# Query projection of a linear-attention layer moved from the front of a graph kernel into its edge loop

## The chip, the cores and the metric

The kernel runs on one core of one Trainium2 chip. Its time is the device time of one execution in microseconds (us); the figure for a version is the median of its runs. All profile times are of one profiled execution, counted from the start of its span.

The core has five engines that run their own instruction queues in order and meet at semaphores: TensorE (PE in the profile, its weight loads PEld), VectorE (DVE), ScalarE (ACT), GpSimd (POOL) and SyncE (SP), which only issues transfers.

## The reference, cut to what matters

The program is two layers of a graph network with 3125 nodes, 256 features and 50000 edges sorted by destination. The change touches the first layer, in which the normalised features go through a graph attention (8 heads) and a linear attention, whose results are added.

```python
# graph attention, over the edges
h = (xn @ W0.T).reshape(n, 8, 32)
logits = leaky_relu(a_s[src] + a_d[dst], 0.2)
alpha = softmax of logits over the edges with the same dst
out1 = elu(segment_sum(alpha[:, :, None] * h[src], dst) + b0)
# linear attention ("mixing layer"), x = rmsnorm(xn)
q, k, v = split(x @ w_qkv)
q = elu(q) + 1;  k = elu(k) + 1
kv = einsum('bnhd,bnhm->bhdm', k, v)
z = 1 / (einsum('bnhd,bhd->bnh', q, k.sum(1)) + 1e-6)
out = einsum('bnhd,bhdm,bnh->bnhm', q, kv, z) @ w_out + b_out
```

So `elu(q) + 1` is `exp(min(q, 0)) + max(q, 0)`. The state `kv` needs all nodes' keys and values; a node's result needs only its own query and `kv`.

## The kernel before, in words

`attention` holds all of this. Nodes lie in T = 26 tiles of 128, edges in 416 tiles of 128. The work has two stages.

**The front.** After the norms (`normal`, `turned`, `projected`), the projected rows go to a table in DRAM, `htab`. Then a loop over u = 0 to 12 handles two node tiles a step. TensorE: `key_values` of both tiles into `bank[t % 2]`, `queries(u)` of both tiles (eight matmuls in float32) into `bank[2 + u % 2]`, and `state` of the two tiles before, which adds keys times values into `psM`, bank 7. ScalarE takes each apart: `key_parts` (Exp, Relu, and a copy of the values), `query_parts` (Exp and Relu into `eq` and `rq`, which lie in the memory of `hot`). VectorE puts them together: `keys` and `queries`, min with 1 and add; the finished queries overwrite the transposed features in `QT`, which nobody needs any more. In between VectorE does `tables` (u = 3) and `node_tables` (u = 4, with the clearing of the accumulator `acc`), and from u = 8 to 11 all engines prepare block 0 of the edges.

**The edge loop.** NB = 26 blocks of 16 edge tiles, one `turn` each. In turn b the engines work on two blocks: they add up block b and prepare block e = b + 1. GpSimd gathers each edge tile's source rows from `htab` with one indirect transfer (L598), 16 to a block, into `rows`, which has room for U = 3 blocks; for block b it waits with `acc_full` until the first sums of block b - 3 are done, group by group. TensorE: `scales`, `terms(e)` (the turned source logits), four `node_terms`, `sums` (a matmul of one-hot times weighted rows, L1309), and one node tile of the linear attention: `numerators(b)`, `heads_turned(b)`, `out(b)`, all in `psM`. VectorE adds each sum into `acc` (L815), weighs rows (L821), computes the softmax maxima and logits, and for the linear attention `heads`, `heads_out` and, in the next turn, `mixed`, whose result overwrites the tile's queries in `QT`. ScalarE makes the one-hots (`onehot`, `onehotT`), the copies `terms` (L1137), `tops` and `heads_turned`, and the Exp in `weights`. A turn has four sections of four edge tiles; the order in each engine's queue is written out by hand in its `turn`.

ScalarE ends the front by waiting for all queries, since its one-hots write where `eq` and `rq` lie:

```python
act.wait_ge(q_ready, T2)
act.wait_ge(tables_set, 1)
weights(0)
```

TensorE's part of a turn before, without the work on block e:

```python
sums(b, 0); numerators(b)
sums(b, 1, (0, 1)); sums(b, 1, (2, 3)); heads_turned(b)
sums(b, 2, (0, 1)); sums(b, 2, (2, 3)); out(b)
sums(b, 3)
```

Of the kernel before, what the change touches and what calls it, by code (L numbers as in the profile page):

```python
# [10 lines left out]
P = 128  # L11
N = 3125
D = 256
# [483 lines left out]
def attention(nc, I, K, htab, dtab, ctab, jtab):  # L497
# [6 lines left out]
    T2 = T // 2  # L504
# [3 lines left out]
    with ExitStack() as ctx:  # L508
# [40 lines left out]
        flat_hot = hot[:, :, :, :].rearrange("p g k n -> p (g k n)")  # L549
        eq, rq = piece(flat_hot, 0, 2, 512), piece(flat_hot, 1024, 2, 512)  # L550
        flat_w = wqkv[:, :, :].rearrange("p c n -> p (c n)")
        o, oT, xn, junk = (flat_w[:, j * D:(j + 1) * D] for j in range(4))
        psA, psX, psM = bank[0:4], bank[6], bank[7]
# [23 lines left out]
        with nc.Block() as block:  # L577
# [61 lines left out]
            def _(dve):  # L639
# [152 lines left out]

                def queries(u):
                    dve.wait_ge(q_parts, u + 1)
                    nc.vector.scalar_tensor_tensor(QT[:, u, :, :, :].rearrange("p c r n -> p (c r n)"), eq[:, u % 2, :], 1.0, rq[:, u % 2, :],
                                                   ALU.min, ALU.add).then_inc(q_ready, 1)

# [144 lines left out]
                def turn(b):  # L942
# [28 lines left out]
                    add(b * BK + 3, ns_[3])  # L971
                    heads(b)
                    weigh(b, 2)
                    heads_out()
                    ns_ = tiles(b, 1)
# [4 lines left out]
                    if ahead:  # L980
                        from_left(e)
                    add(b * BK + 6, ns_[2])
                    if ahead:
# [4 lines left out]
                    ns_ = tiles(b, 2)  # L988
                    add(b * BK + 8, ns_[0])
                    if ahead:  # L990
                        node_sums(e, 1)
                        maxima(e)
                    add(b * BK + 9, ns_[1])
# [41 lines left out]
                for u in range(T2):  # L1035
                    for t in (2 * u, 2 * u + 1):
                        keys(t)
                    queries(u)
                    if u == TABLES:
# [32 lines left out]
            def _(act):  # L1072
# [31 lines left out]

                def query_parts(u):
                    act.wait_ge(q_full, u + 1)
                    if u >= 2:
                        act.wait_ge(q_ready, u - 1)
                    nc.scalar.activation(eq[:, u % 2, :], bank[2 + u % 2][:, :], ACT.Exp)
                    nc.scalar.activation(rq[:, u % 2, :], bank[2 + u % 2][:, :], ACT.Relu).then_inc(q_parts, 1)  # L1110

# [51 lines left out]
                def turn(b):  # L1163
                    e, ahead, further = b + 1, b + 1 < NB, b + 2 < NB
                    onehot(GB * b + 2)
                    if b > 0:
                        squared(b - 1)
                    residual(b)
                    if ahead:
                        onehotT(e, 2)  # L1170
                    onehot(GB * b + 3)
                    if ahead:
                        onehotT(e, 3)
                        onehot(GB * e)
                    heads_turned(b)
                    if ahead:
                        tops(e)
                        onehot(GB * e + 1)
                        weights(e)
                    if further:  # L1180
                        terms(b + 2)
                        for g in range(2):
                            onehotT(b + 2, g)
# [8 lines left out]
                for u in range(T2):  # L1192
                    for t in (2 * u, 2 * u + 1):
                        key_parts(t)
                    query_parts(u)
                    if u == BEGIN - 1:
# [7 lines left out]
                    if u == BEGIN + 3:  # L1204
                        tops(0)
                act.wait_ge(q_ready, T2)
                act.wait_ge(tables_set, 1)
# [12 lines left out]
            def _(pe):  # L1220
# [22 lines left out]

                def queries(u):
                    if u >= 2:
                        pe.wait_ge(q_parts, u - 1)
                    for m in range(C):
                        for c in range(C):
                            last = nc.tensor.matmul(bank[2 + u % 2][:, m * D:(m + 1) * D], wqkv[:, c, m * P:(m + 1) * P],
                                                    QT[:, u, c, :, :].rearrange("p r n -> p (r n)"), start=(c == 0), stop=(c == C - 1))  # L1250
                    last.then_inc(q_full, 1)
# [59 lines left out]
                def numerators(m):  # L1311
                    if m > 0:
                        pe.wait_ge(h0_ready, m)
                    for c in range(C):
                        last = nc.tensor.matmul(psM[:, c * KW:(c + 1) * KW], QT[:, m // 2, c, m % 2, :], kvbd[:, c, :], start=True, stop=True)
                    last.then_inc(num_full, 1)
# [14 lines left out]
                def turn(b):  # L1331
# [7 lines left out]
                    sums(b, 0)  # L1339
                    numerators(b)  # L1340
                    if ahead:
# [4 lines left out]
                    sums(b, 1, (2, 3))  # L1346
                    heads_turned(b)
                    if ahead:
                        node_terms(e, 3)
                    sums(b, 2, (0, 1))  # L1350
                    if ahead:
                        segments(e)
                    sums(b, 2, (2, 3))
                    out(b)
                    sums(b, 3)

# [27 lines left out]
                for u in range(T2):  # L1384
                    key_values(2 * u)
                    key_values(2 * u + 1)
                    queries(u)
                    if u > 0:
# [854 lines left out]
```

## Time and profile before

| | us |
|---|---|
| median of 3 runs | 1905.43 |
| range of the runs | 1905.43 to 1909.14 |
| profiled execution | 1909.91 |
| its span, first to last instruction | 1908.0 |
| TensorE matmul, busy in the span | 1408.2 (74%) |
| VectorE | 1107.4 (58%) |
| GpSimd | 992.5 (52%) |
| ScalarE | 920.5 (48%) |
| mean granted TensorE clock | 0.851 of 2.4 GHz |

A busy share over the whole span says little here, since the stages have different limits. The stages that matter are the front's loop (66.9 to 149.2 us) and the edge loop (149.2 to 710.3 us). The granted clock has two levels, 1.0 (2.4 GHz) and 0.5 (1.2 GHz); a number between them is a mean over the stretch.

### The profile page before, as it was taken

The page shows a single profiled execution, that of the slowest core. Times are in us where ns is not written, and L with a number is a line of the kernel's source. Part 1 is how long each engine was busy: PE and PEld are TensorE (multiplying, and loading weights), DVE is VectorE, ACT ScalarE, POOL GpSimd, SP SyncE. Part 2 cuts the span into 40 slices and gives each one's busy share as a digit, 9 for nine tenths or more (in the row PEclk, how much of TensorE's full clock was granted, in tenths as well). Part 3 has the DMA queues.
Part 4 walks back from the last instruction along what each step waited for, and adds up shares of the span by engine and source line. Part 5 has one row for each costly group of instructions (what it writes and reads, how often), then busy time and mean ns, then how long its engine had stood idle before and what let it go on. Part 6 is the DMA issues. An engine that isn't in the chain of part 4 may idle for free. (4 is left out here: it accounts for less than half of the span.)

```text
span 1908.0 us, 22465 instructions
## 1 busy us (share of the span) xinstructions
PE 1408.2 (74%) x5784; PEld 1032.9 (54%) x5784; DVE 1107.4 (58%) x3163; ACT 920.5 (48%) x2173; POOL 992.5 (52%) x967
## 2 busy tenths in 40 slices
PE   4997867767777765999766776776665763899993
PEld 3665545544555434888555555554544553566662
DVE  4458978878888879946833333344443553355441
ACT  2557866667776645654534444343443342233320
POOL 2384777777777700000077777777776044233332
PEclk9998878887778886999878888788787765899996
DMA  3643445544444403010265555555554731333333
GB/s 114 147 130 95 131 133 142 140 131 132 132 132 141 124 21 113 1 37 1 82 193 162 149 163 163 148 162 162 162 153 134 268 119 68 57 60 59 59 58 92
DMA packets 128681, 222.66 MB, mean 117 GB/s; under 512 B 25377, under 2 KB 90149, under 8 KB 128109
## 3 DMA queue, kind: packets, MB, share of 16 engines
q0 software_dynamic: 50656, 125.37, 26.1%
q1 hardware_dynamic: 77900, 95.86, 15.7%
q8 instruction: 50, 0.82, 0.2%
q14 instruction: 75, 0.61, 0.1%
HBM read 168.44 MB, written 55.90 MB: 118 GB/s over the span
## 5 line engine op out<-in xcount | busy, mean ns | idle before, releaser
L147 POOL DMA_INDIRECT ag_rows<-ztab,src_s x416 | 394.5, 948 | 407.0 <-POOLq L485 280.6
L598 POOL DMA_INDIRECT ga_rows<-htab,src_s x416 | 450.6, 1083 | 201.6 <-issue 117.3
L318 PE MATMUL ag_psA<-ag_rows,ag_hot 128*128 128x256 f32 x832 | 260.3, 468 | 184.9 <-issue 133.0
L166 DVE TENSOR_TENSOR second<-second,ag_psA 128x256 f32 x416 | 175.1, 421 | 303.1 <-PE ag_psA L318 222.3
L318 PEld LDWEIGHTS ag_psA<-ag_rows,ag_hot 128*128 128x128 f32 x832 | 186.4, 233 | 246.1 <-issue 188.5
L1309 PE MATMUL ga_bank<-ga_rows,second 128*128 128x273 f32 x832 | 282.2, 472 | 15.1 <-DVE acc L815 14.1
L237 ACT ACTIVATE ag_off<-iota,base 128x128 f32<-128x128 f32 x416 | 132.6, 389 | 262.5 <-PE ag_psA L318 253.3
L1309 PEld LDWEIGHTS ga_bank<-ga_rows,second 128*128 128x128 f32 x832 | 171.4, 226 | 75.1 <-issue 20.0
L815 DVE TENSOR_TENSOR acc<-acc,ga_bank 128x273 f32 x416 | 177.8, 427 | 34.0 <-PE ga_bank L1309 22.4
L383 POOL DMA_INDIRECT otab<-ex_y,ex_rows x56 | 87.5, 1563 | 188.4 <-DMA otab<-ex_y,ex_rows 150.5
L419 ACT ACTIVATE ex_xT<-ex_psX,ex_beta,ex_gamma 128x128 f32<-128x128 f32 x112 | 45.1, 453 | 186.9 <-PE ex_psX L441 186.9
L821 DVE TENSOR_TENSOR ga_rows<-ga_rows 128x512 f32<-128x512 f32 x208 | 132.8, 679 | 0.0
L1117 ACT ACTIVATE second<-iota,base 128x128 f32<-128x128 f32 x416 | 131.3, 387 | 0.0
L467 PE MATMUL ex_psO<-w,ex_hT 128*128 x448 | 109.8, 389 | 9.6 <-DVE ex_hT L401 9.5
L447 PE MATMUL ex_psU<-w,ex_xT 128*128 x224 | 107.3, 602 | 1.0 <-ACT ex_xT L419 1.0
L1817 PE MATMUL mi_psU<-mi_xT,mi_w 128*128 128x256 f32 x416 | 100.2, 396 | 5.8 <-ACT mi_hT L1758 5.0
L1288 PE MATMUL ga_bank<-ga_parts,ga_hotT 128*128 x416 | 53.3, 205 | 62.1 <-ACT ga_hotT L1131 49.4
L1903 POOL DMA_INDIRECT stab<-sp_xs,slot x50 | 48.8, 977 | 88.5 <-DVE slot L1998 74.1
L1830 PE MATMUL mi_psO<-mi_w,mi_hT 128*128 128x256 f32 x416 | 93.3, 382 | 1.7 <-ACT mi_hT L1758 0.6
L467 PEld LDWEIGHTS ex_psO<-w,ex_hT 128*128 128x128 f32 x448 | 81.7, 192 | 23.5 <-issue 13.9
L1817 PEld LDWEIGHTS mi_psU<-mi_xT,mi_w 128*128 128x128 f32 x416 | 78.2, 197 | 25.2 <-ACT mi_hT L1758 10.4
L1830 PEld LDWEIGHTS mi_psO<-mi_w,mi_hT 128*128 128x128 f32 x416 | 78.0, 190 | 14.6 <-ACT mi_hT L1758 4.3
(446 smaller groups left out, 2402.5 us busy)
## 6 DMA issues: line engine op xcount, KB each, us to landing
stab<-ag_blank SPq DMA_DIRECT2D x40, 662.5 KB
ga_rel<-dtab SPq DMA_DIRECT2D x26, 512.0 KB, 4.1
w<-in_f_W SPq DMA_DIRECT2D x2, 4096.0 KB, 20.3
ex_rows<-stab SPq DMA_DIRECT2D x56, 132.5 KB, 2.1
ga_rows<-htab,src_s POOLq DMA_INDIRECT x416
second<-ctab SPq DMA_DIRECT2D x208, 32.0 KB
ag_rows<-ztab,src_s POOLq DMA_INDIRECT x416, 2.8
htab<-acc SPq DMA_DIRECT2D x2, 1716.0 KB, 8.0
```

The source lines that it names most:

```text
L147: nc.gpsimd.indirect_dma_start(out=rows[:, st % R, k, :], out_offset=None, in_=ztab, in_offset=bass.IndirectOffsetOnAxis(ap=K.src_s[:, st ...
L166: nc.vector.tensor_tensor(K.agg[:, bass.ds(n, 1), :], K.agg[:, bass.ds(n, 1), :], psA[a % G][:, 0:D].unsqueeze(1), ALU.add).then_inc(added, 1)
L237: last = nc.scalar.activation(off[:, st % 2, k, :], K.iota[:, 0:P], ACT.Abs, bias=K.base[:, st * G + k:st * G + k + 1])
L318: nc.tensor.matmul(psA[j][:, 0:D], hot[:, st % 2, j, :], rows[:, st % R, j, :], start=True, stop=True).then_inc(acc_full, 1)
L467: last = nc.tensor.matmul(psO[j % 2][:, 0:D], hT[:, j % 2, m * P:(m + 1) * P], flat(w2[:, bass.ds(e[h], 1), m, :]), start=(m == 0), stop=( ...
L598: nc.gpsimd.indirect_dma_start(out=rows[:, b % U, k, 0:TW], out_offset=None, in_=htab, in_offset=bass.IndirectOffsetOnAxis(ap=K.src_s[:, b ...
L815: nc.vector.tensor_tensor(acc[:, bass.ds(n, 1), :], acc[:, bass.ds(n, 1), :], psA[a % G][:, 0:RW].unsqueeze(1), ALU.add).then_inc(added, 1)
L821: nc.vector.tensor_tensor(by, by, r[:, :, D:TW].unsqueeze(3).broadcast_to([P, 2, HEADS, HD]), ALU.mult).then_inc(wrows_ready, 1)
L1117: last = nc.scalar.activation(hot[:, g, k, :], K.iota[:, 0:P], ACT.Abs, bias=K.base[:, q * G + k:q * G + k + 1])
L1309: nc.tensor.matmul(psA[k][:, 0:RW], hot[:, g, k, :], rows[:, b % U, g * G + k, :], start=True, stop=True).then_inc(acc_full, 1)
L1817: last = nc.tensor.matmul(psU[m % 2][:, 0:2 * P], w1[:, c, m * P:(m + 1) * P], xT[:, c, :], start=(c == 0), stop=(c == C - 1))
L1830: last = nc.tensor.matmul(psO[r][:, 0:D], hT[:, m, r * P:(r + 1) * P], w2[:, m, :], start=(m == 0), stop=(m == M - 1))
```

## The change

The query projection of tiles 2 and up leaves the front. Step u = 0 keeps `queries(0, bank[2])`. In every even turn b up to 22 the queries of tiles b + 2 and b + 3 are made: TensorE runs `queries(b // 2 + 1, psM)` after the first section's sums (with the wait for `h0_ready` ahead of it), ScalarE `query_parts` between `onehotT(e, 2)` and `onehot(4b + 3)`, VectorE `queries` after `from_left`. The arithmetic is written otherwise: ScalarE makes `exp(-relu(-q))` in one buffer `qe` in two activations, the second in place, and VectorE adds `max(q, 0)`, read from PSUM. `numerators(b)` moves from the end of section 0 to the end of section 1 and waits for the queries that share `psM`; `heads(b)` and `heads_out` on VectorE move from section 0/1 to section 2, `heads_turned(b)` from section 1 to the end of 2, `out(b)` from the end of section 2 into the middle of 3. On ScalarE `tops(e)` now comes ahead of `heads_turned(b)`. The wait of ScalarE for all queries is gone. `o`, `oT`, `xn` and `junk` move in `wqkv`, so that the query weights stay whole.

```diff
-        eq, rq = piece(flat_hot, 0, 2, 512), piece(flat_hot, 1024, 2, 512)
-        flat_w = wqkv[:, :, :].rearrange("p c n -> p (c n)")
-        o, oT, xn, junk = (flat_w[:, j * D:(j + 1) * D] for j in range(4))
+        qe = sb("qe", [P, 2 * D])
+        o, oT, xn, junk = (wqkv[:, j // 2, (1 + j % 2) * D:(2 + j % 2) * D] for j in range(4))
...
# VectorE
-                def queries(u):
+                def queries(u, ps):
                     dve.wait_ge(q_parts, u + 1)
-                    nc.vector.scalar_tensor_tensor(QT[...], eq[:, u % 2, :], 1.0, rq[:, u % 2, :],
-                                                   ALU.min, ALU.add).then_inc(q_ready, 1)
+                    nc.vector.scalar_tensor_tensor(QT[...], ps[:, :], 0.0, qe[:, :],
+                                                   ALU.max, ALU.add).then_inc(q_ready, 1)
...
-                    heads(b)
                     weigh(b, 2)
-                    heads_out()
...
                     if ahead:
                         from_left(e)
+                    if b % 2 == 0 and b // 2 + 1 < T2:
+                        queries(b // 2 + 1, psM)
                     add(b * BK + 6, ns_[2])
...
                     add(b * BK + 8, ns_[0])
+                    heads(b)
                     if ahead:
                         node_sums(e, 1)
+                    heads_out()
+                    if ahead:
                         maxima(e)
# ScalarE
-                def query_parts(u):
+                def query_parts(u, ps):
                     act.wait_ge(q_full, u + 1)
-                    if u >= 2:
-                        act.wait_ge(q_ready, u - 1)
-                    nc.scalar.activation(eq[:, u % 2, :], bank[2 + u % 2][:, :], ACT.Exp)
-                    nc.scalar.activation(rq[:, u % 2, :], bank[2 + u % 2][:, :], ACT.Relu).then_inc(q_parts, 1)
+                    if u >= 1:
+                        act.wait_ge(q_ready, u)
+                    nc.scalar.activation(qe[:, :], ps[:, :], ACT.Relu, scale=-1.0).then_inc(achain, 1)
+                    settled()
+                    nc.scalar.activation(qe[:, :], qe[:, :], ACT.Exp, scale=-1.0).then_inc(q_parts, 1)
...
                     if ahead:
                         onehotT(e, 2)
+                    if b % 2 == 0 and b // 2 + 1 < T2:
+                        query_parts(b // 2 + 1, psM)
                     onehot(GB * b + 3)
                     if ahead:
                         onehotT(e, 3)
                         onehot(GB * e)
+                        tops(e)
                     heads_turned(b)
                     if ahead:
-                        tops(e)
                         onehot(GB * e + 1)
...
-                act.wait_ge(q_ready, T2)
# TensorE
                 def numerators(m):
                     if m > 0:
                         pe.wait_ge(h0_ready, m)
+                    pe.wait_ge(q_ready, min(m // 2 + 2 - m % 2, T2))
...
                     sums(b, 0)
-                    numerators(b)
+                    if b % 2 == 0 and b // 2 + 1 < T2:
+                        if b > 0:
+                            pe.wait_ge(h0_ready, b)
+                        queries(b // 2 + 1, psM)
...
                     sums(b, 1, (2, 3))
-                    heads_turned(b)
+                    numerators(b)
...
                     sums(b, 2, (2, 3))
+                    heads_turned(b)
+                    sums(b, 3, (0, 1))
                     out(b)
-                    sums(b, 3)
+                    sums(b, 3, (2, 3))
```

In the front's loops of all three engines `queries(u)` and `query_parts(u)` become `if u == 0: queries(0, bank[2])` and `if u == 0: query_parts(0, bank[2])`; TensorE's `queries` loses its wait for `q_parts`.

## Rows read from the trace of the kernel before

**Rows 1.** Windows: busy us of each engine in three stages, then clock, DMA share, GB/s.
```profile
66.90:149.20 82.30, 81.80 (x348) 53.48 (x346) 38.96 (x81) 44.45 (x115) 54.65 (x48) 1.00 0.57 142
250.00:670.00 420.00, 308.62 (x1292) 211.44 (x1292) 339.29 (x1026) 289.59 (x684) 326.77 (x305) 0.81 0.48 133
670.00:710.30 40.30, 28.52 (x112) 18.03 (x112) 31.38 (x88) 20.69 (x51) 0.00 (x0) 0.87 0.02 4
```
**Rows 2.** The gathers' line: min/median/max ns, first and last start.
```profile
L598 POOL DMA_INDIRECT ga_rows<-htab,src_s x416: 940/946/8453, 74.9 to 668.2; - x139
```
**Rows 3.** Timeline of GpSimd: gathers 48, 49 and 416 (start, us, instruction, idle before).
```profile
142.59 1.27 POOL L598 DMA_INDIRECT ga_rows<-htab,src_s  x1 [0.30 <-issue]
161.88 0.94 POOL L598 DMA_INDIRECT ga_rows<-htab,src_s  x1 [18.02 <-PE ga_bank L1309]
...
668.21 1.46 POOL L598 DMA_INDIRECT ga_rows<-htab,src_s  x1 [0.30 <-issue]
```
**Rows 4.** Timeline of ScalarE: the logits copy of three turns.
```profile
172.06 0.40 ACT L1137 ACTIVATE ga_a_src<-ga_rows 128x128 f32<-128x128 f32 x1
190.41 0.40 ACT L1137 ACTIVATE ga_a_src<-ga_rows 128x128 f32<-128x128 f32 x1
428.71 0.41 ACT L1137 ACTIVATE ga_a_src<-ga_rows 128x128 f32<-128x128 f32 x1 [4.03 <-DMA ga_rows<-htab,src_s]
```
**Rows 5.** Timeline, TensorE's rows: one step of the front's loop and the next's start.
```profile
97.57 3.60 PE L1241 MATMUL ga_bank<-second,first 128*128 128x512 f32 x8
...
101.00 1.89 PE L1249 MATMUL ga_bank<-first,second 128*128 128x256 f32 x8
...
102.73 1.06 PE L1257 MATMUL ga_bank<-ga_vb,second 128*128 128x129 f32 x8
...
103.62 3.60 PE L1241 MATMUL ga_bank<-second,first 128*128 128x512 f32 x8
```
**Rows 6.** Timelines of ScalarE and TensorE at the end of the front.
```profile
146.21 0.39 ACT L1103 ACTIVATE ga_vb<-ga_bank 128x256 f32<-128x256 f32 x1
...
149.24 0.32 ACT L1147 ACTIVATE ga_rows<-ga_z 128x128 f32<-128x128 f32 x1 [0.76 <-DVE first L795]
...
157.76 3.85 PE L1309 MATMUL ga_bank<-ga_rows,second 128*128 128x273 f32 x8
```
**Rows 7.** Timeline, VectorE's rows: first, longest and next-keys instruction around the clearing.
```profile
98.60 0.40 DVE L766 COPY node<-acc 128x416 f32<-128x416 f32 x1
...
100.55 5.97 DVE L769 MEMSET acc<- 128x7098 f32 x1 [1.48 <-issue]
...
108.93 0.74 DVE L787 SCALAR_TENSOR_TENSOR second<-second 128x256 f32<-128x256 f32 x2
```
**Rows 8.** Windows of 2 us after the front (columns as rows 1).
```profile
151.00:153.00 2.00, 0.56 (x2) 0.50 (x2) 0.12 (x1) 1.97 (x6) 0.00 (x0) 0.66 0.00 0
...
161.00:163.00 2.00, 2.00 (x14) 1.73 (x12) 1.69 (x7) 1.93 (x5) 0.94 (x1) 0.78 0.04 8
```
**Rows 9.** Timelines of VectorE and GpSimd: two gathers and the instructions beside them.
```profile
123.05 0.69 DVE L795 SCALAR_TENSOR_TENSOR first<-second 128x512 f32<-128x512 f32 x1 [1.73 <-ACT second L1110]
...
123.23 1.33 POOL L598 DMA_INDIRECT ga_rows<-htab,src_s  x1 [0.30 <-issue]
...
91.61 0.95 POOL L598 DMA_INDIRECT ga_rows<-htab,src_s  x1 [0.30 <-issue]
91.69 0.59 DVE L757 COPY base<-ga_bank 128x416 f32<-128x416 f32 x1 [0.15 <-PE ga_bank L1396]
```
**Rows 10.** Groups: ScalarE's one-hot; and its waits, 160 to 700 us (total, times, longest).
```profile
L1120 ACT ACTIVATE second<-second,ones 128x512 f32<-128x512 f32 x104 | 75.1, 722 | 3.4
...
ACT ga_rows L1147 <- DVE ga_z L908: 47.1, 22, 2.2
```
**Rows 11.** Windows of GpSimd's gathers: two neighbouring blocks of 16.
```profile
404.36:427.20 22.84, 17.96 (x17) 0.85 0.47 130
427.20:448.44 21.24, 16.37 (x17) 0.76 0.51 140
```

More of the change, by code:

```diff
@@ L791, in keys @@
                         nc.vector.tensor_scalar(kb[:, t % 4, :], kb[:, t % 4, :], K.real[:, t:t + 1], None, ALU.mult).then_inc(k_ready, 1)
-                def queries(u):
+                def queries(u, ps):
                     dve.wait_ge(q_parts, u + 1)
-                    nc.vector.scalar_tensor_tensor(QT[:, u, :, :, :].rearrange("p c r n -> p (c r n)"), eq[:, u % 2, :], 1.0, rq[:, u % 2, :],
-                                                   ALU.min, ALU.add).then_inc(q_ready, 1)
+                    nc.vector.scalar_tensor_tensor(QT[:, u, :, :, :].rearrange("p c r n -> p (c r n)"), ps[:, :], 0.0, qe[:, :],
+                                                   ALU.max, ALU.add).then_inc(q_ready, 1)
                 def state():
@@ L1037, in _ @@
                         keys(t)
-                    queries(u)
+                    if u == 0:
+                        queries(0, bank[2])
                     if u == TABLES:
@@ L1194, in _ @@
                         key_parts(t)
-                    query_parts(u)
+                    if u == 0:
+                        query_parts(0, bank[2])
                     if u == BEGIN - 1:
@@ L1242, in key_values, with queries @@
                     last.then_inc(kv_full, 1)
-                def queries(u):
-                    if u >= 2:
-                        pe.wait_ge(q_parts, u - 1)
+                def queries(u, ps):
                     for m in range(C):
                         for c in range(C):
-                            last = nc.tensor.matmul(bank[2 + u % 2][:, m * D:(m + 1) * D], wqkv[:, c, m * P:(m + 1) * P],
+                            last = nc.tensor.matmul(ps[:, m * D:(m + 1) * D], wqkv[:, c, m * P:(m + 1) * P],
                                                     QT[:, u, c, :, :].rearrange("p r n -> p (r n)"), start=(c == 0), stop=(c == C - 1))
@@ L1386, in _ @@
                     key_values(2 * u + 1)
-                    queries(u)
+                    if u == 0:
+                        queries(0, bank[2])
                     if u > 0:
```

## The prediction

> **What bounds the kernel now.** I read the stages first. Two of them belong to the change: the key/value loop of the front, from 66.9 to 149.2 us, and the 26 blocks of the edge loop up to 710.3 us [rows 1]. In the front TensorE is busy 81.8 of 82.3 us: it is the bound there. In the edge loop no compute engine is full: from 250 to 670 us VectorE has 339 us of 420, TensorE 309, ScalarE 290 [rows 1].
>
> The gathers are next, 416 of 0.946 us median on GpSimd [rows 2]. In the order of time they show the real bound: the third block's last gather starts at 142.59 and ends at 143.86, GpSimd then waits 18.02 us for TensorE's first sums of block 0 (its row buffer must come free), and from 161.88 to the end of the last gather at 669.67 it never pauses longer than the 0.30 us between issues [rows 3]. So 368 gathers take 507.8 us, 1.380 us each, 22.08 us a block. The edge loop ends a fixed tail behind the last gather (40.6 us, two more turns). Its end is therefore the start at 161.88 plus 507.8 plus the tail, and only three things move it: when the first sums finish, the pace of gathers, the tail.
>
> Is there room in a turn? With rows at hand a turn lasts 18.35 us (ScalarE's copy of the next block's logits at 172.06 and at 190.41 us); further on the same copy waits up to 4 us for a gather before it (4.03 at 428.71) [rows 4]. The turns are 3.7 us shorter than the gathers they wait for.
>
> **What leaves the front.** One step u of the loop takes 6.05 us (97.57 to 103.62), of which the eight query matmuls hold TensorE from 101.00 to 102.73, 1.73 us [rows 5]. Queries 1 to 12 leave. The last chain that leads to turn 0 goes over ScalarE: its last key/value copy ends at 146.60 (146.21 + 0.39), and the first edge weights start at 149.24 only behind query 12 [rows 6]. So 11 x 1.73 = 19.0 us come off ahead of that copy, and 149.24 - 146.60 = 2.6 us behind it: 21.7 us.
>
> What comes back: VectorE spends 98.60 to 108.93 us, 10.3 us, in one piece on the node tables and the clearing of the accumulator, and makes no keys. Today TensorE has two query groups to do meanwhile, and the next step takes 6.80 us for 6.05, 0.8 of stall [rows 7]. Following its queue from the end of keys(9) without queries: kv(10), kv(11), two state steps, kv(12), kv(13) end 8.7 us on, keys(10) come 12.0 us on, and kv(14) starts at 13.0 where without a stall it would start at 9.55. That is 3.45 us of stall for today's 0.8, minus 2.6 us. The block-0 preparation at u = 8 to 11 stays under TensorE: by the durations of today ScalarE is ready with each one-hot and value copy 0.3 us or more before it is asked. The front gets 21.7 - 2.6 = 19.0 us shorter if the clock holds.
>
> It may not. At 149.14 TensorE runs dry; between 151 and 153 the granted clock is 0.66, so it has fallen towards its lower level within the pause, and between 161 and 163 it still averages 0.78 [rows 8], though matmuls are dense from 157.76 [rows 6]. My new stall holds a pause of 3.3 us. At the lower level for some 4.5 us afterwards, TensorE gets half of that done: 2.2 us lost. I take the fall: 19.0 - 2.2 = 16.8 us. The Trainium skill ("TensorE: Matmul & The Clock Gate", HAM oscillation) says the same against this change, that each long enough gap puts the array at half rate and the re-warming is paid again; by it the sum is 16.8, and without it 19.0.
>
> The cap is GpSimd itself: it finishes its third block at 143.86, so it can start the fourth no earlier than at 144.16, 17.7 us sooner. Some of the 12 removed VectorE operations held a gather back: L795 at 123.05 runs for 0.69 us and the gather at 123.23 takes 1.33 us; I see three such, 1.1 us. The copy L757 at 91.69 reads PSUM and leaves the gather at 91.61 at 0.95 us [rows 9]. The cap is 17.7 to 18.8, above 16.8.
>
> **What the turns get.** In turns 0, 2, ... 22 (12 of 26): TensorE eight matmuls, 1.73 us at the full clock, 3.46 at the lower, which it mostly has at that place. ScalarE a Relu and an Exp of the width of L1120, 0.72 us each, 1.4 us [rows 10]. VectorE the max-add, between 0.6 and 0.75 us (L795 has 0.69); it reads one operand from PSUM, like L757, so I count no held gather for it. Queued behind ScalarE's wait for the matmuls are onehot(4b+3) and onehotT(e,3), and TensorE's fourth node group waits for the latter. Put into a turn at the slower clock: ScalarE comes to the wait at +7.3 us (from the logits copy), the matmuls end at +10.8, the two activations at +12.2, onehotT(e,3) at +15.5 instead of +10.5; TensorE waits some 1.7 us for it, tops and logits follow 2.5 us late. Today ScalarE idles 2.1 us for the logits in each turn [rows 10], and part is absorbed. Even turns: 18.35 plus 2 to 4, 21 to 22 us. Odd turns: heads and projection one section later make ScalarE's onehot(4e+1) end about 0.8 us behind the logits, at most +0.8, so 18.4 to 19.2. A pair is 40 to 41.5 us; a pair of gather blocks is 44.08 (22.84 and 21.24 of two neighbours [rows 11]). Cover: the gathers. Without it the 12 even turns would cost 12 x 3 = 36 us.
>
> Turn 0 is nearest to the bound, since it frees the buffer GpSimd asks for. Its groups 1, 2, 3 finish today at 164.7, 168.2, 172.7; new 16.8 earlier, but 2.6, 4.3 and 5.9 later by the queries, the moved numerators and projection: 150.5, 155.7, 161.8. GpSimd wants them at 150.6, 156.1, 161.6 when it restarts at 145.1. Cost 0 to 1 us, I take 0.3.
>
> Tail: no queries in turns 24 and 25, but the later projection: 0 to 1.5, I take 0.7. SyncE and GpSimd issue the same transfers in the same order. Nothing behind the edge loop changes, and it waits for its end.
>
> **Sum**: 16.8 - 0.3 - 0.7 = 15.8 us. The profiled execution took 1909.9 us (span 1908.0 and 1.9 around it), so 1894.1 on its terms; the median of three is 1905.4, 4.5 lower than the profiled one, and I forecast the median, 1889.6, rounded to 1890.
>
> **Rivals.**
> 1. *The gather pace shifts.* Of 1.380 us a gather 0.13 is not in its 0.945 + 0.30: VectorE holds it back, in a pattern locked to the turn, so blocks take 21.24 or 22.84 [rows 11]. The even turns get another pattern. If the 12 even ones move by 0.8 us each, that is 10 us either way: 1900 or 1880. The Trainium skill ("GPSIMD Engine Reference", Specifications) names the kind: VectorE instructions with two SBUF inputs contend. Count and kind in a turn stay as they are, which speaks for a mean of zero; each sign gets 0.11.
> 2. *The clock does not fall in the new stall.* 19.0, capped at 18.2, less 1.0: 17.2 us, 1888. The pause at 149, which the clock did not outlive, speaks against it. Chance 0.12.
> 3. *The turns become the bound (slower).* Place: ScalarE's wait for q_full in an even turn, with h0_ready, the matmuls, Relu, Exp, max-add and numerators in one row on psM. It decides once a pair exceeds 44.1 us, that is 7.4 us above two turns of 18.35; each us beyond costs 12 us. At 8.7 us (7.4 + 15.8/12) the gain is gone, at 9.1 the kernel takes 1910. I see 2 to 5. Against it: the waits for gathers in today's turns [rows 4]. Chance 0.06.
> 4. *The turns don't start earlier*, because something other than TensorE sets the end of the front (the tables stored in DRAM, GpSimd's third block): 1905. The chain at 149 hangs on query 12 alone [rows 6], and the third block of gathers is done at 143.86 [rows 3]. Chance 0.05.
>
> **How the numbers follow.** Forecast 0.55, pace 0.22, clock 0.12, turns 0.06, no earlier start 0.05. The likeliest's own range is 1886 to 1894 (front 14.5 to 18.8, the two small costs 0 to 2.5). With the pace's half of it on either side, 1882 to 1899 holds 0.8. A difference under 0.2%, 3.8 us, cannot be told from none. Faster takes the forecast, the clock case and nearly all of the pace: 0.89. Same: 0.06. Slower: 0.05.
>
> **What would show it.** GpSimd's pause ahead of gather 49 shrinks from 18.0 to about 1 us and that gather starts near 145 us. L1249's first 8 stand in the front and 96 in the edge loop. TensorE has a pause of 3 us near 100 us with a clock under 1.00 behind it. The step takes 4.3 us. ScalarE still waits for gathers at most turns' starts. Last gather near 653 us. The prediction is wrong if GpSimd has new waits for TensorE beyond turn 2, if a block of gathers averages under 21.7 or over 22.5 us, or if the pause before gather 49 stays above 4 us.

## The result, and the profile after

| | before | after |
|---|---|---|
| median, us | 1905.86 (4 runs, 1905.43 to 1909.14) | 1874.72 (4 runs, 1869.92 to 1879.93) |
| ratio, 95% interval | | 0.9833, 0.9801 to 0.9866 |
| profiled execution, us | 1909.91, span 1908.0 | 1871.75, span 1870.0 |
| mean granted clock of TensorE | 0.851 | 0.861 |

The kernel is 31 us faster (1.7%), about twice the 15.8 us forecast, and 7 us under the low end of the range. The two profiled spans differ by 38.0 us. Three places in the trace divide that. The edge loop ends, and the middle stage issues its first transfer, at 677.32 us instead of 710.78: 33.5 us. The stages behind took 1192.7 us for 1197.2. Their code is the same, and over all profiled kernels of this study they took 1191.6 to 1199.7 us, so these 4.5 us are no effect of the change.

The gathers' line of the after kernel (min/median/max ns, first and last start, what their engine waited for), which answers to [rows 2]:

```profile
L598 POOL DMA_INDIRECT ga_rows<-htab,src_s x416: 940/947/7353, 74.3 to 635.7; - x139
its engine sat idle before it (us, times) until:
  issue: 117.0, 384
  DMA htab<-acc: 56.9, 1
  PE ga_bank L1315: 13.8, 31
```

The timeline of GpSimd in after, at gathers 48 and 49 and at the last, which answers to [rows 3] (L1315 is the matmul of the sums, L1309 before):

```profile
140.78 0.95 POOL L598 DMA_INDIRECT ga_rows<-htab,src_s  x1 [0.30 <-issue]
146.41 0.94 POOL L598 DMA_INDIRECT ga_rows<-htab,src_s  x1 [4.69 <-PE ga_bank L1315]
...
635.68 0.95 POOL L598 DMA_INDIRECT ga_rows<-htab,src_s  x1 [0.30 <-issue]
```

Gather 49 starts 15.5 us earlier (146.41 for 161.88). From there to the end of the last, 636.63, the 368 gathers take 490.2 us, where they took 507.8 [rows 3]: 21.31 us a block for 22.08. That is 17.6 us, more than the early start itself. GpSimd still never pauses longer than 0.3 us in between, and the tail behind it is 40.7 us for 41.1. So 15.5 + 17.6 + 0.4 = 33.5: the gathers still bind, they start earlier, and **they run faster**. The sum of what the 368 take beyond 0.945 us each, by rows of two decimals, was 48.7 us and is 31.0.

The front of after, TensorE's rows around the clearing (L1249 makes keys and values, L1263 the state). They answer to [rows 5, 7]:

```profile
95.75 3.60 PE L1249 MATMUL ga_bank<-second,first 128*128 128x512 f32 x8
102.53 2.09 PE L1263 MATMUL ga_bank<-ga_vb,second 128*128 128x129 f32 x8 [3.18 <-DVE second L787]
104.41 5.58 PE L1249 MATMUL ga_bank<-second,first 128*128 128x512 f32 x8
109.83 1.05 PE L1263 MATMUL ga_bank<-ga_vb,second 128*128 128x129 f32 x8
```

After the 3.18 us pause eight state matmuls take 2.09 us for 1.05 and eight key/value matmuls 5.58 for 3.60. The windows of 2 us there (columns as rows 1) show the granted clock at its lower level, 0.50, where before it is 1.00:

```profile
101.50:103.50 2.00, 0.97 (x4) 0.97 (x5) 1.51 (x5) 0.93 (x4) 1.49 (x2) 0.52 0.43 123
103.50:105.50 2.00, 2.00 (x8) 1.48 (x7) 0.61 (x2) 0.83 (x4) 1.60 (x2) 0.50 0.40 101
107.50:109.50 2.00, 2.00 (x5) 0.81 (x4) 0.42 (x1) 0.94 (x3) 1.70 (x2) 0.77 0.46 125
```

What lengthens a gather? I laid each of the 368 over VectorE's instructions. 113 of them take over 0.04 us too long, 48.1 us in sum, and all 113 have one form: the gather ends 0.82 us (within 0.12) after the end of a VectorE instruction whose inputs all lie in SBUF, one with two (L903 reads the same one twice). In after they are 135 with 30.0 us. `weigh` (L821) holds most, 35.95 us before and 18.64 after; then the leaky relu L903 with 4.98 and 5.83, and L897 with 4.17 and 2.56. No instruction with an operand in PSUM (`add` L815, in after the queries' L795, L842) holds one. An unheld gather takes 0.945 us, so by its end a hold is counted from 0.945 - 0.82 = 0.12 us after the gather's own start to the end of VectorE's instruction (of two weighings back to back, of the second); an instruction that ends before that moment costs nothing.

Whether an instruction that *starts* within those 0.12 us holds the gather is another matter. L903 starts 0.03 to 0.06 us after a gather's start 128 times in the eleven traces here, and holds it each time. A weighing that doesn't follow another and starts 0.02 to 0.13 us after a gather's start is found 62 times in the ten traces but e4's, and it holds none, like this one in before:

```profile
238.19 0.94 POOL L598 DMA_INDIRECT ga_rows<-htab,src_s  x1 [0.30 <-issue]
238.26 1.25 DVE L821 TENSOR_TENSOR ga_rows<-ga_rows 128x512 f32<-128x512 f32 x2
```

VectorE's recorded starts lie some 0.08 us before the recorded end of the instruction ahead, so they need not be the moment at which it begins to read; why L903 and a weighing differ stays open. For a weighing the line lies about at the gather's start: from 0.04 us ahead of it to 0.02 behind, both outcomes occur.

Most of the difference lies at one place, the first two weighings of a turn, in `first_group`. In the 24 turns that have gathers beside it they cost 20.0 us before, some in every turn, and 5.4 us after, in 14 of them. The timeline of before at this place, all engines, rows of other lines left out (first number the start, second the time taken):

```profile
170.75 1.30 POOL L598 DMA_INDIRECT ga_rows<-htab,src_s  x1 [0.30 <-issue]
...
170.80 0.42 DVE L903 SCALAR_TENSOR_TENSOR ga_lrelu<-ga_arg 128x272 f32<-128x272 f32 x1
...
171.65 0.32 ACT L1147 ACTIVATE ga_rows<-ga_z 128x128 f32<-128x128 f32 x1 [2.16 <-DVE ga_z L908]
...
172.26 1.27 DVE L821 TENSOR_TENSOR ga_rows<-ga_rows 128x512 f32<-128x512 f32 x2
172.35 2.01 POOL L598 DMA_INDIRECT ga_rows<-htab,src_s  x1 [0.30 <-issue]
```

Read it as one chain. The gather at 170.75 is held by L903, which ends at 171.22, and so ends itself at 172.05, 0.82 later. The next one starts 0.30 on, at 172.35, which is 1.54 us behind L903's start in every turn where L903 holds a gather, 14 of the 24. L903 also starts the chain logits, Exp on ScalarE, first weighing, and that takes 1.46 us in every turn. So the weighing (172.26) is 0.09 us ahead of the gather, 14 times over, and holds it: 172.26 + 1.27 + 0.82 = 174.35, the gather's end. The two engines are in step. In the ten turns where L903 held none, the weighing catches a gather for 0.52 us. The same place in after:

```profile
297.11 1.31 POOL L598 DMA_INDIRECT ga_rows<-htab,src_s  x1 [0.30 <-issue]
297.16 0.42 DVE L903 SCALAR_TENSOR_TENSOR ga_lrelu<-ga_arg 128x272 f32<-128x272 f32 x1
...
297.62 0.72 ACT L1126 ACTIVATE second<-second,ones 128x512 f32<-128x512 f32 x1
...
298.25 0.30 ACT L1153 ACTIVATE ga_rows<-ga_z 128x128 f32<-128x128 f32 x1
...
298.72 0.94 POOL L598 DMA_INDIRECT ga_rows<-htab,src_s  x1 [0.30 <-issue]
...
298.85 1.27 DVE L821 TENSOR_TENSOR ga_rows<-ga_rows 128x512 f32<-128x512 f32 x2
```

ScalarE no longer stands idle for the logits: with `heads_turned` and the one-hot `onehot(4e + 1)` behind it later, L1126 still runs when they are ready, and Exp starts 0.2 us later after L903. The lag is 1.68 us for 1.46, the weighing starts 0.13 us *after* the gather, and the gather takes 0.94 us.

This is the theory that the experiments test: **the early start is worth what the front gives up, and the rest comes from the order of ScalarE's queue, by way of when the weighing meets a gather.** Its rivals are that the earlier start itself shifts the pattern; the queries in the even turns do it; the turns are shorter and the gathers less pressed.

### The profile page after: what moved, and what is told of

Read it like the earlier page. It is cut to its first block and busy times, and to the rows that moved or that the text cites. A ratio compares the mean times of both kernels' runs of the same rounds, so it can differ in the third digit from the quotient of the medians.

```text
span 1870.0 us, 22491 instructions
## 1 busy us (share of the span) xinstructions
PE 1409.4 (75%) x5784; PEld 1031.6 (55%) x5784; DVE 1103.8 (59%) x3163; ACT 921.9 (49%) x2173; POOL 972.3 (52%) x967
## 3 DMA queue, kind: packets, MB, share of 16 engines
q1 hardware_dynamic: 77900, 95.86, 15.8%
## 5 line engine op out<-in xcount | busy, mean ns | idle before, releaser
L598 POOL DMA_INDIRECT ga_rows<-htab,src_s x416 | 431.5, 1037 | 187.7 <-issue 117.0
L1315 PE MATMUL ga_bank<-ga_rows,second 128*128 128x273 f32 x832 | 283.7, 477 | 2.7 <-DVE acc L815 2.4
L1315 PEld LDWEIGHTS ga_bank<-ga_rows,second 128*128 128x128 f32 x832 | 176.5, 231 | 50.2 <-DVE acc L815 8.9
L815 DVE TENSOR_TENSOR acc<-acc,ga_bank 128x273 f32 x416 | 177.7, 427 | 34.9 <-PE ga_bank L1315 21.3
L821 DVE TENSOR_TENSOR ga_rows<-ga_rows 128x512 f32<-128x512 f32 x208 | 133.5, 683 | 0.0
L1294 PE MATMUL ga_bank<-ga_parts,ga_hotT 128*128 x416 | 51.8, 198 | 45.9 <-ACT ga_hotT L1137 44.4
```

The source lines that it names most:

```text
L598: nc.gpsimd.indirect_dma_start(out=rows[:, b % U, k, 0:TW], out_offset=None, in_=htab, in_offset=bass.IndirectOffsetOnAxis(ap=K.src_s[:, b ...
L815: nc.vector.tensor_tensor(acc[:, bass.ds(n, 1), :], acc[:, bass.ds(n, 1), :], psA[a % G][:, 0:RW].unsqueeze(1), ALU.add).then_inc(added, 1)
L821: nc.vector.tensor_tensor(by, by, r[:, :, D:TW].unsqueeze(3).broadcast_to([P, 2, HEADS, HD]), ALU.mult).then_inc(wrows_ready, 1)
L1315: nc.tensor.matmul(psA[k][:, 0:RW], hot[:, g, k, :], rows[:, b % U, g * G + k, :], start=True, stop=True).then_inc(acc_full, 1)
```

## The experiments

Medians and ratios are against the kernel before on the same chip (its median 1904.1 to 1905.9). The other columns are from each profiled execution, in us: start of gather 49, the 368 gathers, their lengthening beyond 0.945 each, the lag from L903 to the first weighing in most turns, and what the first weighings hold.

| kernel | median | ratio (95%) | gather 49 | 368 take | longer by | lag | first holds |
|---|---|---|---|---|---|---|---|
| before | 1905.86 | | 161.88 | 507.8 | 48.7 | 1.46 | 20.0 |
| after | 1874.72 | 0.9833 (0.9801-0.9866) | 146.41 | 490.2 | 31.0 | 1.68 | 5.4 |
| e1 no queries | 1891.23 | 0.9927 (0.9908-0.9947) | 145.89 | 506.9 | 47.9 | 1.46 | 19.5 |
| e2 order only | 1893.86 | 0.9942 (0.9923-0.9961) | 160.95 | 492.8 | 33.6 | 1.68 | 8.3 |
| e3 three banks | 1882.61 | 0.9879 (0.9857-0.9901) | 141.38 | 493.7 | 34.5 | 1.68 | 7.1 |
| e4 weights in PSUM | 1890.18 | 0.9921 (0.9901-0.9941) | 146.60 | 495.0 | 8.9 | 1.88 | 0 |
| e5 one small copy | 1907.04 | 1.0005 (0.9995-1.0014) | 161.89 | 507.6 | 48.4 | 1.56 | 21.2 |
| e9 three copies | 1893.42 | 0.9942 (0.9925-0.9959) | 162.01 | 494.9 | 35.6 | 1.75 | 11.0 |
| e6 weights first | 1888.51 | 0.9909 (0.9885-0.9933) | 147.00 | 499.4 | 38.7 | 1.46 | 17.8 |
| e8b no turn queries | 1879.59 | 0.9867 (0.9849-0.9886) | 145.65 | 492.7 | 33.4 | 1.68 | 5.3 |
| e7 clearing cut up | 1867.10 | 0.9804 (0.9780-0.9827) | 138.60 | 490.2 | 31.0 | 1.69 | 7.2 |

### e1: the early start alone

The kernel before, with queries 1 to 12 not made at all; the numerators of every tile use the queries of tiles 0 and 1. The order of the turns stays.

```diff
-                    queries(u)
+                    if u == 0:
+                        queries(u)
```

> The kernel before, in which queries 1 to 12 are not made at all: every node tile of the linear attention takes the queries of tiles 0 and 1 from a tile of their own, so most of its output is left out. Turn order and turns are those of before. Theory 1 (the change won 15.5 us by an earlier start of the edge loop and another 17.6 us because its new turns let VectorE hold fewer gathers back): gather 49 starts near 146 instead of 161.88 us, the 368 gathers from there still take 505 to 510 us (before 507.8, after 490.2), the time falls by 14 to 17 us to about 1890. Theory 2 (the pace comes from the early start alone, since the loop then enters another phase between turn and gathers): 368 gathers take 488 to 494 us and the time falls by 30 or more to 1875. Theory 3 (the front is not what starts the loop): gather 49 stays above 158.

Gather 49 starts 16.0 us earlier, the gathers keep their pace (506.9), the lag keeps its 1.46 us, and the median falls by 13 to 15 us. The front is worth what the forecast said; the pace is not a consequence of the earlier start.

### e2: the order alone

The kernel before, all queries in the front, with only the new order of numerators, heads, projection and `tops` in the turns (VectorE, ScalarE, TensorE as in the diff of the change).

> The kernel before with only the order of the turn changed (numerators, heads, projection one section later, tops ahead of the turned heads); all queries stay in the front. Gather 49 starts at 162 in every theory. Theory 1a (the later sections alone change which VectorE instruction meets which gather): 368 gathers take 488 to 498 us, time 1890 to 1895. Theory 1b (it is the query work in the even turns that keeps turn and gathers out of step): 505 to 510 us, time 1905. Theory 2 (early start): 507.

Gather 49 stays at 160.95, yet the 368 gathers take 492.8 us, 15.0 less than before, and the lag is 1.68 us. With e1, the two halves add up: 16.0 us of start and 15.0 of pace in these traces, against 15.5 and 17.6 in after. By the ratios they give 0.73% and 0.58%, 1.31% together; the intervals of the two sum to 0.9 to 1.7% and after has 1.3 to 2.0%.

### e3 and e4: what the weighing reads

If the holds come from two SBUF inputs, they vanish when one input lies in PSUM. A bank had to be freed for that, so e3 is the control: after, with three banks instead of four for the sums. e4 is e3 with the edge weights written to PSUM too, and read there by `weigh`.

```diff
+                    nc.scalar.activation(psW, z[:, :, :], ACT.Exp)
                     nc.scalar.activation(rows[:, b % U, :, D:TW], z[:, :, :], ACT.Exp)
...
-                        nc.vector.tensor_tensor(by, by, r[:, :, D:TW].unsqueeze(3)..., ALU.mult)
+                        nc.vector.tensor_tensor(by, by, psW[:, k:k + 2, :].unsqueeze(3)..., ALU.mult)
```

> The changed kernel with three PSUM banks for the edge sums instead of four; it is the control for the next run. TensorE waits for the add three sums back. Expected in all theories: between 1875 and 1890 us, 368 gathers in 488 to 500 us, since the gathers hide the waits.

> The same as the control with three banks, but ScalarE writes the edge weights a second time, into the freed PSUM bank, and VectorE's weighing (L821, 208 instructions of 0.68 us) reads them from there: it has one SBUF input instead of two. Theory of the hold (a gather is held back until a VectorE instruction with two SBUF inputs ends): the lengthened gathers that end 0.82 us after a weighing vanish, 18 of the 31 us of lengthening, so 368 gathers take 472 to 480 us unless the turns bind, time 10 to 17 us under the control. Rival (gathers are lengthened by something that comes with the weighing's place in the turn, such as DMA traffic): lengthening stays at 30 us and the time within 3 us of the control or above it by the second Exp.

The weighings hold 23.8 us of gathers in e3 and none in e4; all lengthening falls from 34.5 to 8.9 us, with the weighing itself as long as before (678 ns). It isn't that the weighings miss the gathers in e4: 92 gathers have one running 0.12 us into them, for 93 in e3. That is the hold, shown by its cause. The time was a miss: I had expected e4 to be faster than e3, and it is 7.6 us slower. The gathers bind in neither. In both no logits copy waits for a gather, and the edge loop ends 49.8 us (e3) and 54.7 us (e4) behind the last gather, where after has 40.7: the turns set the end, and the control was already past the point where a faster gather could show in the time. In e4 GpSimd waits for TensorE, as its waits from 140 to 700 us show (total, times, longest; the first row is the 0.3 us between any two gathers):

```profile
POOL ga_rows L599 <- issue: 98.9, 324, 0.5
POOL ga_rows L599 <- PE ga_bank L1317: 43.8, 47, 2.9
```

Less the usual 0.3 each, GpSimd pauses some 27 us in the edge loop, about what the gathers gained. In the two traces e4's loop ends 11.4 us later than e3's. Of that 4.9 us lie ahead of the first edge weights (ScalarE's first Exp at 134.06 for 129.17: e4's front loop began 1.9 us later, and TensorE's clock fell in it and not in e3, see below), and 6.5 us in the 26 turns with their second Exp. So e3 and e4 show the hold and its cure, but not its price.

### e5 and e9: the delay by itself

If it is a matter of when the weighing starts, then a delay ahead of Exp in the kernel *before* must make that kernel faster. e5 puts one copy of 8 columns there, e9 three.

```diff
                     act.wait_ge(z_ready, b + 1)
+                    for j in range(3):
+                        nc.scalar.activation(pause[:, 8 * j:8 * j + 8], K.ones[:, 0:8], ACT.Identity)
                     nc.scalar.activation(rows[:, b % U, :, D:TW], z[:, :, :], ACT.Exp)
```

> The kernel before with one more ScalarE instruction a turn, a copy of 8 columns (some 0.2 us) between the wait for the logits and the Exp of the weights. Nothing is taken away. Theory of the lock step: in the kernel before, the first weighing of each turn starts 1.46 us after L903, just ahead of the gather that L903 had held back and that comes again 1.54 us after it, so it holds that gather or the next in all of its turns (20.0 us of 48.7 us of lengthening). 0.2 us later the gather is through first: holds by the first weighing fall from 20 to 5 to 9 us, 368 gathers take 490 to 498 instead of 507.8 us, and the time falls by 8 to 15 us although work was added. Rival (the later sections of the linear attention bring the pace, by spreading VectorE's work in the middle of the turn): 505 to 512 us and a time within 3 us of before, or some us above it.

> The kernel before with three of the small ScalarE copies ahead of the Exp instead of one. One copy moved the first weighing by only 0.10 us, to 1.56 us behind L903 and 0.00 to 0.01 us behind the start of the released gather, and it still held it in all turns; in the changed kernel the weighing starts at 1.68, 0.13 us behind the gather's start, and does not. Three copies, at 0.10 us each, put it at 1.76, 0.21 us behind. Theory of the lock step: the first weighing no longer holds a gather in the turns in which L903 held the one before (14 of them, 1.06 us each); its holds fall from 20 to 6 to 10 us, 368 gathers take 490 to 499 us, and the time falls to 1890 to 1898 though 78 instructions were added. Rival (the order of the sections brings the pace): 505 to 512 us, time 1905 to 1909 as with one copy.

e5 missed: the copy took 0.21 us by itself but moved the weighing by only 0.10. GpSimd's and VectorE's timelines in e5:

```profile
172.35 2.11 POOL L599 DMA_INDIRECT ga_rows<-htab,src_s  x1 [0.30 <-issue]
```

```profile
172.36 1.28 DVE L822 TENSOR_TENSOR ga_rows<-ga_rows 128x512 f32<-128x512 f32 x2
```

The weighing starts 0.01 us *after* the gather and still holds it, for 1.16 us. At this place the lag must thus pass some value between 1.56 us (e5, where each of these gathers is caught) and 1.68 us (after, where 15 of 17 lose 0.04 us or nothing). e9 has 1.75, and 78 more instructions on ScalarE make the kernel before **faster**, by 11.2 us. The hold is not gone but moved: where L903 held a gather, the weighing ends 0.1 us too late for the next; where it held none, 0.81 (11.0 us in all). The same place in e9, GpSimd and then VectorE, where a gather was caught:

```profile
171.63 0.94 POOL L599 DMA_INDIRECT ga_rows<-htab,src_s  x1 [0.30 <-issue]
172.88 1.75 POOL L599 DMA_INDIRECT ga_rows<-htab,src_s  x1 [0.30 <-PE ga_bank L1312]
```

```profile
170.78 0.42 DVE L904 SCALAR_TENSOR_TENSOR ga_lrelu<-ga_arg 128x272 f32<-128x272 f32 x1
...
172.53 1.27 DVE L822 TENSOR_TENSOR ga_rows<-ga_rows 128x512 f32<-128x512 f32 x2
```

Again the end: 172.53 + 1.27 + 0.82 = 174.62, against 172.88 + 1.75 = 174.63. e9 has the front, the queries and the sections of before, and more work in each turn, so none of the three rivals can have made it faster: the delay alone brings 12.9 of the 17.6 us.

The Trainium skill states the kind of this hold. "GPSIMD Engine Reference", Specifications, has VectorE instructions with two SBUF inputs contend with GpSimd. By its "SBUF — State Buffer", Who interferes with whom, an instruction with at most one SBUF input doesn't contend outside of VectorE's 2-port modes. The traces agree with both: in before and after each of the 113 and 135 held gathers ends 0.82 us behind an instruction with two SBUF inputs. The same page of the Trainium skill, SBUF: two separate sides, also says that whichever of the two starts first gets the shared pair for its whole instruction. That describes the weighings that hold a gather, but not the rest: L903 starts 0.05 us after the gather and holds it, and a weighing that starts within an unheld gather runs its usual time (1.25 us at 238.26, 1.27 at 298.85) instead of waiting for the gather's end.

### e6: the order taken back

After, with one pair of lines swapped, so that Exp again waits idle for the logits.

```diff
                     if ahead:
-                        onehot(GB * e + 1)
                         weights(e)
+                        onehot(GB * e + 1)
```

> The changed kernel with one swap in ScalarE's turn: weights(e) ahead of onehot(4e+1), so that the Exp follows the logits at once, as it did before the change. Theory of the lock step: the first weighing starts 1.46 us after L903 again in place of 1.68, its holds rise from 5.4 to 15 to 20 us, 368 gathers take 500 to 508 us in place of 490.2, time 1884 to 1892. Rival (sections): 488 to 494 us, time 1872 to 1880, since the sections stay where they are.

The lag returns to 1.46 us, the first weighings hold 17.8 us again, and the 368 gathers take 499.4 us, 9.2 more than in after. The sections lie as in after, so the lag does follow from the place of this line, and the holds from the lag. Of the 17.6 us by which the change had shortened the gathers 9.2 come back and 8.4 don't.

The median rises by 13.8 us, but that number is not the price of the holds. The swap also makes the turns longer: ScalarE stands idle for the logits again, and the early turns take 23.15 and 20.04 us, where after has 20.8 and 18.4. The logits copies of e6, three early ones and the last, and then the last of after:

```profile
181.64 0.40 ACT L1143 ACTIVATE ga_a_src<-ga_rows 128x128 f32<-128x128 f32 x1
204.79 0.40 ACT L1143 ACTIVATE ga_a_src<-ga_rows 128x128 f32<-128x128 f32 x1
224.83 0.40 ACT L1143 ACTIVATE ga_a_src<-ga_rows 128x128 f32<-128x128 f32 x1
...
651.94 0.40 ACT L1143 ACTIVATE ga_a_src<-ga_rows 128x128 f32<-128x128 f32 x1
```

```profile
638.77 0.41 ACT L1143 ACTIVATE ga_a_src<-ga_rows 128x128 f32<-128x128 f32 x1 [3.07 <-DMA ga_rows<-htab,src_s]
```

In e6 no copy waits for a gather, from the first turn to the last, and the loop ends 45.9 us behind the last gather. Its turns set its end. In the traces the loop ends 15.0 us later than in after: 9.8 us by the last gather's end and 5.2 us behind it.

### e8b: the cost of the queries in the turns

After, without the queries of tiles 2 and up: the numerators use those of tiles 0 and 1, kept in `qe`. The turns keep the new order.

> The changed kernel without the queries in the turns: all node tiles take the queries of tiles 0 and 1, most of the linear attention's output is left out. It asks what the projection costs where it now lies. My prediction: next to nothing, since the gathers cover it: time within 3 us of the changed kernel (1874.7), 368 gathers in 488 to 495 us as with the new order alone (492.8). Rival (the even turns of 21 to 24 us bind part of the time): 368 gathers take less than 488 us, time 1865 to 1870.

The 368 gathers take 492.7 us, 2.5 *more* than with the queries, and the median is 4.9 us higher (the intervals of the two ratios just overlap). In the traces the edge loop ends 2.6 us later; the rest lies in the unchanged stages behind. So no cost of the work moved into the even turns can be seen, as forecast. Where the 2.5 us come from is the pattern again (the weighings hold 21.9 us in all for 18.6); which turn differs first I didn't follow.

### e7: the clearing in seven pieces

After, with the 5.97 us memset of `acc` cut into seven, one in each step from u = 5 on.

```diff
-                    nc.vector.memset(acc[:, :, :], 0.0).then_inc(acc_zero, 1)
...
+                    if TABLES + 2 <= u:
+                        c0 = 4 * (u - TABLES - 2)
+                        if c0 < T:
+                            z0 = nc.vector.memset(acc[:, c0:min(c0 + 4, T), :], 0.0)
+                            if c0 + 4 >= T:
+                                z0.then_inc(acc_zero, 1)
```

> The changed kernel with the clearing of the accumulator cut from one 5.97 us memset into seven, one in each step u = 5 to 11. My prediction's step on the stall: TensorE's pause near 100 us (3.18 us in the trace after) and the clock's fall behind it cost 2.65 + 2.2 us of the front; both go, gather 49 starts 4 to 5 us earlier, at 141 to 142.5, and the time falls by about as much, to 1868 to 1872, if the pace stays. Rival (the front's end is set by something else by now, or the gain is given back by the pace): gather 49 above 145 or time within 2 us of the changed kernel.

This has the lowest median of all: 1867.10 us, ratio 0.9804 to before. Its interval overlaps that of after, so the 7.6 us between the two medians rest on the trace more than on the times. The TensorE rows of its front show no pause and the clock kept, 4.33 us from step to step:

```profile
94.69 3.60 PE L1254 MATMUL ga_bank<-second,first 128*128 128x512 f32 x8
98.13 1.05 PE L1268 MATMUL ga_bank<-ga_vb,second 128*128 128x129 f32 x8
99.02 3.60 PE L1254 MATMUL ga_bank<-second,first 128*128 128x512 f32 x8
102.46 1.05 PE L1268 MATMUL ga_bank<-ga_vb,second 128*128 128x129 f32 x8
103.35 3.60 PE L1254 MATMUL ga_bank<-second,first 128*128 128x512 f32 x8
```

Gather 49 starts 7.8 us earlier than in after, the pace is the same, and the edge loop ends 7.9 us earlier (669.44 for 677.32), where 4 to 5 were expected. The stall was larger than I had it, 6.3 us, and 1.1 us is none of it: this front's loop began at 66.81 instead of 67.87. The gathers of the front profited as well: in after the one beside the clearing takes 7.35 us, here none does, and the third block is done at 134.57 for 141.73, so GpSimd is no limit to the early start.

## Why the prediction missed: its steps, one by one

**What binds** was right for after. Gather 49, the pace of the gathers and the tail carried the end of its edge loop, and its last logits copy waits 3.07 us for a gather. It is so in the other kernels too, but not in e3, e4 and e6, where the turns bind.

**The front, 21.7 us less 2.6 and 2.2.** ScalarE's first weights come at 133.72 for 149.24 [rows 6], 15.5 us earlier; the loop started some 0.8 us later by itself, so 16.3 for 16.8. The step is 4.33 us as forecast. The stall and the clock behind it were a little undersized: together 6.3 us (3.2 of pause and what frames it, 1.0 and 2.0 of slow matmuls) where the working had 3.45 + 2.2. With the 0.8 of today's stall that is 21.7 + 0.8 - 6.3 = 16.2.

**The clock.** It fell, in after and in four of the five experiments with the same pause (e1, e4, e6, e8b: eight key/value matmuls in 5.50 to 5.67 us). In e3 it did not: the same 3.17 us of pause, then 1.16 and 3.70 us.

```profile
100.71 1.16 PE L1263 MATMUL ga_bank<-ga_vb,second 128*128 128x129 f32 x8 [3.17 <-DVE second L787]
101.74 3.70 PE L1249 MATMUL ga_bank<-second,first 128*128 128x512 f32 x8
```

So rival 2 is a real outcome, one in the six executions looked at, and worth 2.8 us. There GpSimd itself set the start, as the working's cap had it: gather 49 starts at 141.38, 0.3 us behind the end of the third block.

**The restart of GpSimd.** Forecast 145.1, measured 146.41, with a pause of 4.69 us ahead of it where I had written about 1, and over 4 as a sign of error. The start was nearly right; the pause was longer because the third block ended at 141.73 and not at 143.86 (0.6 of it an earlier first gather, the rest fewer holds in the front, 1.5 us for the 1.1 I saw), and because of the 1.3 us by which the start was late.

**The turns.** An even turn early in the loop takes 20.8 us (logits copies at 177.46 and 198.27), an odd one 18.4 (to 216.71), by the working 21 to 22 and 18.4 to 19.2. ScalarE's waits from 160 to 640 us in after show where it goes, now at L1114 for the queries and at L1167 for the turned heads, and still at the gathers (L1143):

```profile
ACT second L1167 <- PE ga_bank L1328: 50.3, 23, 3.3
ACT ga_a_src L1143 <- DMA ga_rows<-htab,src_s: 21.4, 12, 4.0
ACT ga_qe L1114 <- PE ga_bank L1255: 20.0, 11, 3.3
```

The wait of Exp for the logits, 47.1 us in [rows 10], is gone from the list. Still the cover is thinner than the working had it: in after the first copy that waits for a gather is at 360.6 us, and 12 of 25 do in the whole loop, where in before it is at 229.4 and 21 do. The sign "at most turns' starts" didn't come true, and a swap of two lines (e6) was enough to make the turns bind. Turn 0 and the tail (0.3 and 0.7 us) cost nothing measurable; rivals 3 and 4 didn't come about. The queries' L795 held no gather, as the working had it.

**The step that failed** is the pace: "the even turns get another pattern", a mean of zero, at most 10 us either way with 0.11 on each sign. It was 17.6 us, a block of gathers at 21.31 us, under the 21.7 that the working itself named as a sign of error. Three things were wrong in it. It looked for the cause in the twelve even turns and in the queries; e8b keeps the pace without them (492.7 us), and e2 has it from the order alone, in all turns. It argued from the count and kind of VectorE's instructions, which indeed stay as they are; but the count doesn't set the loss, only when they start against a gather. And a mean of zero doesn't hold for a pattern that is in step: at this place the kernel before lost in 24 of 24 turns, 14 times 1.06 us of the 1.27 that a pair of weighings can take at most, and 10 times 0.52. All six kernels here with a lag of 1.68 us or more and the weighing unchanged in what it reads, in either version, lost less (5.3 to 11.0 us). The working even had the delay, "`onehot(4e+1)` end about 0.8 us behind the logits", in its lines on the odd turns. It asked what that costs the turn, which has cover, and not what it does to the meeting with the gathers, which have none. How much of the 17.6 us the lag brings is known only between limits: 12.9 us come with it in e9, and 9.2 go with it in e6, where the turns bind besides. Which of the other moved instructions bring the rest stays open.

## What to carry to other kernels

Where one engine's instructions hold another's, look at the distance between their starts at each place in the loop: if it is the same in every turn, the two are in step, and the loss there is a choice of the order that a shift of some tenths of a microsecond can undo, or bring. The few per cent by which instructions on the critical engine are too long (here 0.13 us in 1.38) deserve a term of their own, worked out place by place and not as a mean. And when work is taken away from beside a long instruction that it covered, cut the long one up first: in e7 the gathers start 7.8 us earlier, most of it by that.

## What the runs showed of the hardware that I had not expected

- An indirect gather of 0.945 us that is held by a VectorE instruction with two SBUF inputs ends 0.82 us after that instruction. The recorded starts don't draw one line: a weighing that starts 0.01 us after the gather held it in e5, those that start 0.02 to 0.13 us after held none of 62, and L903 at 0.03 to 0.06 us held all of 128.
- With one of the two inputs in PSUM the same weighing, as long as before, held none (e4).
- The gather beside the memset of 5.97 us takes 7.35 us in after and 8.45 before, and ends 0.82 us after the cast that follows the memset. It had started 0.34 us before the memset's recorded start (1.45 in before), and in e7 a gather that starts inside a piece of the memset of 0.97 us takes 0.94 us. So it isn't the rule above that holds it; what does stays open.
- The same pause of 3.2 us of TensorE at the same place ended in the lower clock in five of six profiled executions, and without in one.
